# Thirteen layer norms move from blocks of their own into the blocks that use them

### What is the reference?

```python
def _layernorm(x, axis=-1, eps=1e-05):
    m = jnp.mean(x, axis=axis, keepdims=True)
    v = jnp.var(x, axis=axis, keepdims=True)
    return (x - m) / jnp.sqrt(v + eps)
```

### Which lines change?

`layer_norm` is gone. Each of its thirteen norms is now a `Norm` object in the stage of the block that uses it, and each engine's stream in that block begins with the norm's part. The streams then wait for single groups of the norm (`norm.wait`). In three places two norms follow each other in one block; the second has `before` (shared squares, no table load) and a `source` wait for each mean. The separate ScalarE table loads of blocks that use Exp or Relu are dropped, since the norm's table set is kept. The residual additions on GpSimd signal a semaphore instead of draining. `feed_forward` accumulates its second product in bank 4 instead of 6, and each semaphore set has 48 members instead of 32.

```diff
-    SIZE = 32
+    SIZE = 48
@@ class Norm
-        self.sq = st.sb(f"{tag}_squares", [D, T])
+        if before is not None:
+            squares = before.sq
+        self.sq = st.sb(f"{tag}_squares", [D, T]) if squares is None else squares
@@ Norm.tensor, mean
+            if self.source is not None:
+                self.source(pe, g)
             nc.tensor.matmul(k.ps[:, c], mean_w, self.src[:, c]).then_inc(self.mean_ready, 1)
@@ Norm.scalar
-        nc.scalar.preload_act_table_set("natural_log_exp_and_others")
+        if self.before is None:
+            nc.scalar.preload_act_table_set("natural_log_exp_and_others")
@@ Norm.add
-            self.k.nc.gpsimd.tensor_tensor(to[:, c], to[:, c], what[:, c], ALU.add)
-        pool.drain()
+            self.k.nc.gpsimd.tensor_tensor(to[:, c], to[:, c], what[:, c], ALU.add).then_inc(added, 1)
-
-def layer_norm(k, src, dst, tag, gain=None, bias=None, add_to=None, add=None, final=None):
-    with Stage(k.nc) as st:
-        norm = Norm(k, st, src, dst, tag, gain=gain, bias=bias, final=final)
-        with st.block() as block:
-            block.tensor(norm.tensor)
-            block.scalar(norm.scalar)
-            block.vector(norm.vector)
...
@@ softmax_attention (l0a, l2x)
-    if not normed:
-        layer_norm(k, k.x, k.h, tag + "_ln")
     with Stage(nc) as st:
+        norm = None if normed else Norm(k, st, k.x, k.h, tag + "_ln")
@@ its gpsimd stream
+                if norm is not None:
+                    norm.wait(pool, 0)
                 stage(0, 0, 0)
@@ its tensor stream
+                if norm is not None:
+                    norm.tensor(pe)
+                    norm.wait(pe, 0)
                 if score_bias is not None:
                     pe.wait_ge(bias_cast, count(1))
                 query(0, 0)
+                if norm is not None:
+                    norm.wait(pe, G - 1)
                 pe.wait_ge(q_sb, count(1))
                 key(0, 0)
@@ its scalar stream
-                if rel is None:
-                    nc.scalar.preload_act_table(ACT.Exp)
+                if norm is not None:
+                    norm.scalar(act)
@@ its vector stream
+                if norm is not None:
+                    norm.vector(dve)
@@ feed_forward, tensor stream
-                    m = nc.tensor.matmul(k.bank(6), chunks[i][3], final(chunks[i])[:, i % 2], start=(i == 0),
+                    m = nc.tensor.matmul(k.bank(4), chunks[i][3], final(chunks[i])[:, i % 2], start=(i == 0),
...
-                first(0, 0)
+                if norm is None:
+                    first(0, 0)
+                else:
+                    norm.tensor(pe)
+                    norm.wait(pe, 4)
+                    first(0, 0)
+                    norm.wait(pe, G - 1)
@@ l1_attn
-    layer_norm(k, k.x, k.h, "l1a_ln")
     with Stage(nc) as st:
+        l0_added = st.sem("l0f_added@pool")
+        out_norm = Norm(k, st, k.h, k.h, "l0f_ln2", gain=k.w("l0f_gamma"), bias=k.w("l0f_beta"))
+        norm = Norm(k, st, k.x, k.h, "l1a_ln", before=out_norm, source=lambda eng, g: eng.wait_ge(l0_added, count(g + 1)))
@@ l2_attn
+            norm = Norm(k, st, hs, xn, "l2a_ln2", gain=k.w("l2a_ln_w"), bias=k.w("l2a_ln_b"), before=first,
+                        source=lambda eng, g: first.wait(eng, G - 1))
@@ l3_attn
+            first = Norm(k, st, k.x, k.h, "l3a_ln")
+            norm = Norm(k, st, k.h, n, "l3a_ln1", gain=k.w("l3a_g1"), bias=k.w("l3a_b1"), before=first, source=first.wait)
@@ l3_xattn, gpsimd stream
+                    nc.gpsimd.tensor_tensor(k.x[:, c], k.x[:, c], k.h[:, c], ALU.add).then_inc(added, 1)
```

More of the change, by code:

```diff
@@ L141, with __init__ @@
 class Norm:
-    def __init__(self, k, st, src, dst, tag, gain=None, bias=None, final=None, side=None):
+    def __init__(self, k, st, src, dst, tag, gain=None, bias=None, final=None, side=None, before=None, source=None,
+                 squares=None):
         self.k, self.src, self.dst, self.gain, self.bias, self.final, self.side = k, src, dst, gain, bias, final, side
+        self.before, self.source = before, source
         (self.mean_ready, self.centred, self.squared, self.var_ready, self.logged, self.rstd_ready, self.scaled, self.normed) = st.sem(
@@ L240, in vector, with add @@
         scale(G - 1)
-    def add(self, pool, to, what):
+    def add(self, pool, to, what, added):
         with pool.Fori(0, G) as g:
@@ L749, in l0_xattn @@
     nc = k.nc
-    layer_norm(k, k.x, k.h, "l0x_ln")
     with Stage(nc) as st:
+        norm = Norm(k, st, k.x, k.h, "l0x_ln")
         (zeroed, staged, q_mm, k_mm, v_mm, q_sb, k_sb, v_sb, s_mm, mask_step, raw, masked, max_ready, s_ready, e_ready,
@@ L808, in project @@
                     m.then_inc(s_mm, 1)
+                norm.tensor(pe)
+                norm.wait(pe, 3)
                 project(0)
+                norm.wait(pe, G - 1)
                 def step(g, par, last):
@@ L895, in _, with feed_forward @@
                 turns(dve, step)
-def feed_forward(k, tag, func, chunks, target, out_bias=None, gates=None, tail=None, src=None, store=None, beside=None):
+def feed_forward(k, tag, func, chunks, target, out_bias=None, gates=None, tail=None, src=None, store=None, beside=None,
+                 norm=None, add_to=None):
     nc, n = k.nc, len(chunks)
@@ L919, in feed_forward @@
             f"h_mm@pe rest_mm@pe acted@act multiplied@dve hidden@{final_by} out_mm@pe out_done@dve").split()])
+        if norm is not None:
+            norm = Norm(k, st, *norm)
+        if add_to is not None:
+            added = st.sem(tag + "_added@pool")
         if store is not None:
@@ L955, in second @@
                             pe.wait_ge(plain_in, count(16))
-                            m = nc.tensor.matmul(k.bank(6), tail, gates.plain[:, bass.ts(g, GW)], start=False, stop=True)
+                            m = nc.tensor.matmul(k.bank(4), tail, gates.plain[:, bass.ts(g, GW)], start=False, stop=True)
                         m.then_inc(out_mm, 1)
@@ L973, in _ @@
             def _(act):
-                nc.scalar.preload_act_table(func)
+                if norm is not None:
+                    norm.scalar(act)
+                if norm is None or func is not ACT.Relu:
+                    nc.scalar.preload_act_table(func)
                 with act.Fori(0, G) as g:
@@ L1018, in _ @@
                         sp.wait_ge(beside_in, count(32 * G))
+            if add_to is not None:
+                @block.gpsimd
+                def _(pool):
+                    norm.add(pool, *add_to, added)
             @block.vector
             def _(dve):
+                if norm is not None:
+                    norm.vector(dve)
                 with dve.Fori(0, G) as g:
@@ L1039, in _ @@
                     dve.wait_ge(out_mm, count(g + 1))
+                    if add_to is not None:
+                        dve.wait_ge(added, count(g + 1))
                     if out_bias is not None:
-                        nc.vector.scalar_tensor_tensor(target[:, c], k.bank(6), out_bias, target[:, c],
+                        nc.vector.scalar_tensor_tensor(target[:, c], k.bank(4), out_bias, target[:, c],
                                                        ALU.add, ALU.add).then_inc(out_done, 1)
                     else:
-                        nc.vector.tensor_tensor(target[:, c], target[:, c], k.bank(6), ALU.add).then_inc(out_done, 1)
+                        nc.vector.tensor_tensor(target[:, c], target[:, c], k.bank(4), ALU.add).then_inc(out_done, 1)
 class Gates:
@@ L1269, in l0_ffn @@
 def l0_ffn(k):
-    layer_norm(k, k.x, k.h, "l0f_ln")
     feed_forward(k, "l0f", ACT.Relu, [(k.w(f"l0f_w1_{i}"), k.w(f"l0f_b1_{i}"), None, k.w(f"l0f_w2_{i}"), None)
-                                      for i in range(4)], k.h, out_bias=k.w("l0f_b2"))
-    layer_norm(k, k.h, k.h, "l0f_ln2", gain=k.w("l0f_gamma"), bias=k.w("l0f_beta"), add_to=k.x)
+                                      for i in range(4)], k.h, out_bias=k.w("l0f_b2"), norm=(k.x, k.h, "l0f_ln"))
 def l1_ffn(k, ema):
@@ L1358, in _ @@
                 nc.gpsimd.memset(ve[:, :, :, :], 0.0).then_inc(zeroed, 1)
+                out_norm.add(pool, k.x, k.h, l0_added)
+                norm.wait(pool, 0)
                 stage(0, 0)
@@ L1418, in value @@
                     x.then_inc(v_mm, 1)
+                out_norm.tensor(pe)
+                norm.tensor(pe)
+                norm.wait(pe, 0)
                 query(0)
+                norm.wait(pe, G - 1)
                 key(0)
@@ L1492, in invert @@
                     nc.scalar.activation(rd[:, :], rd[:, :], ACT.Exp, scale=-1.0).then_inc(rd_ready, 1)
-                nc.scalar.preload_act_table_set("natural_log_exp_and_others")
+                out_norm.scalar(act)
+                norm.scalar(act)
                 nc.scalar.mul(tiny[:, 0], k.w("c_by_h"), 1e-6)
@@ L1541, in running_sum @@
                     nc.vector.tensor_tensor(dk[:, :], qf[:, :], kc[:, :], ALU.mult).then_inc(dk_ready, 1)
+                out_norm.vector(dve)
```

(46 more changed lines are left out.)

2 lines of the change are left out of this document (removed).

### What does the profiler show before the change?

One profiled execution on the slowest core, in us unless ns is written; L12 is line 12 of the kernel. 1 busy time (PEld: TensorE's weight loads), 2 busy tenths in 40 slices (PEclk: granted clock), 3 DMA queues, 4 the chain that ended last, 5 costly groups with the idle time before them and its releaser, 6 DMA issues. The chain is left out here.

```text
span 2502.9 us, 44887 instructions
## 1 busy us (share of the span) xinstructions
PE 2156.3 (86%) x16018; PEld 1184.5 (47%) x16018; DVE 1518.5 (61%) x2054; ACT 1109.3 (44%) x1846; POOL 368.9 (15%) x336
## 2 busy tenths in 40 slices
PE   5998888886886978968878699999888888899999
PEld 2664335532663337636656344444363373344443
DVE  4996337755894352759889555555553276655555
ACT  4764456421774362656667422222554435322222
POOL 1450011011111000005445100000001111300000
PEclk8999999997997986989999899999998968999999
DMA  4000000046440810000000011111100000233333
GB/s 199 2 2 5 0 0 2 1 128 201 113 117 20 174 14 2 0 1 2 3 2 2 12 55 50 50 50 50 61 0 0 0 1 1 62 107 104 106 107 90
DMA packets 67566, 118.44 MB, mean 47 GB/s; under 512 B 23400, under 2 KB 24424, under 8 KB 66792
## 3 DMA queue, kind: packets, MB, share of 16 engines
q1 hardware_dynamic: 67440, 116.63, 15.9%
HBM read 97.14 MB, written 19.46 MB: 47 GB/s over the span
## 5 line engine op out<-in xcount | busy, mean ns | idle before, releaser
L942 PE MATMUL banks<-h_normed,weights_experts 128*128 (+1 forms) x512 | 264.3, 598 | 7.2 <-PEq L1104 7.2
L945 PE MATMUL banks<-h_normed,weights_experts 128*128 (+1 forms) x512 | 263.3, 596 | 0.0
L979 ACT ACTIVATE l2f_activated<-banks 128x512 f32<-128x512 f32 x128 | 76.4, 597 | 260.4 <-PE banks L942 260.4
L979 ACT ACTIVATE l3f_activated<-banks 128x512 f32<-128x512 f32 x128 | 76.4, 597 | 258.9 <-PE banks L942 258.9
L1029 DVE TENSOR_TENSOR l2f_multiplied<-l2f_activated,banks 128x512 f32<-128x512 f32 x128 | 88.0, 688 | 142.4 <-PE banks L945 142.3
L1029 DVE TENSOR_TENSOR l3f_multiplied<-l3f_activated,banks 128x512 f32<-128x512 f32 x128 | 87.8, 686 | 140.7 <-PE banks L945 140.7
L942 PEld LDWEIGHTS banks<-h_normed,weights_experts 128*128 128x128 f32 x512 | 97.9, 192 | 130.5 <-issue 130.5
L945 PEld LDWEIGHTS banks<-h_normed,weights_experts 128*128 128x128 f32 x512 | 98.1, 192 | 124.1 <-issue 124.1
L161 PE MATMUL banks<-x_residual,weights_first 128*128 128x512 f32 (+1 forms) x192 | 117.4, 723 | 39.5 <-DMA weights_first<-packed_first 11.5
L377 POOL TENSOR_TENSOR l2x_probs<-l2x_probs,l2x_small 128x1024 f32<-128x1024 f32 x64 | 121.7, 1902 | 145.6 <-DVE l2x_small L676 145.6
L951 PE MATMUL banks<-l2f_hidden,weights_experts 128*128 128x512 f32 x256 | 131.5, 595 | 6.0 <-DVE l2f_hidden L1036 6.0
(11 more groups left out here) (498 smaller groups left out, 4468.7 us busy)
## 6 DMA issues: line engine op xcount, KB each, us to landing
l3f_gates_spread<-l3f_gate_rows SPq DMA_DIRECT2D x128, 256.0 KB, 3.5
relative_scores<-l1r_rows SPq DMA_DIRECT2D x64, 256.0 KB, 3.9
l1x_rel<-relative_scores SPq DMA_DIRECT2D x64, 256.0 KB, 3.9
l2f_gates_spread<-l2f_gate_rows SPq DMA_DIRECT2D x64, 256.0 KB, 3.4
l1f_gates_spread<-l1f_gate_rows SPq DMA_DIRECT2D x64, 128.0 KB, 3.3
weights_shared<-packed_shared SPq DMA_DIRECT2D x1, 4255.0 KB, 23.6
l2k_toeplitz<-l2k_rows SPq DMA_DIRECT2D x16, 256.0 KB, 4.7
weights_experts<-packed_l3f SPq DMA_DIRECT2D x1, 3472.0 KB, 11.9
```

Of the source, the lines that this page charges most:

```text
L942: m = nc.tensor.matmul(k.bank(i % 2), w1, hg)
L945: nc.tensor.matmul(k.bank(2 + i % 2), w3, hg).then_inc(rest_mm, 1)
L979: ins = nc.scalar.activation(a[:, i % 2], k.bank(i % 2), func)
```

### How long did it take before?

| | before |
|---|---|
| median of 3 runs | 2499.7 us (2494.31 to 2507.28) |
| profiled execution | 2504.7 us, span 2502.9 us |
| mean granted TensorE clock | 0.923 of full speed |
| TensorE matmul (PE) busy | 2156.3 us, 86% |
| VectorE (DVE) busy | 1518.5 us, 61% |
| ScalarE (ACT) busy | 1109.3 us, 44% |
| GpSimd (POOL) busy | 368.9 us, 15% |
| L951, l2f experts' second product, x256 | 131.5 us busy, mean 595 ns |

### Faster or slower?

New time over old: 0.9868, so faster.

The changed kernel takes 2464.58 us (median of 4 runs, 2461.1 to 2467.26) against 2499.98 us (4 runs, 2494.31 to 2507.28): a ratio of 0.9868, 95% interval 0.9837 to 0.9898, or 35.4 us less. The profiled execution spans 2465.5 us (2502.9 before), at a mean granted TensorE clock of 0.928 (0.923 before).

The account below looks back on a forecast made before the run. Around a norm the kernel was taken as bound by latency, not by any engine's total work. Savings of 5.5 + 5 + 3 + 30, given as 43 us, took 2499.7 to 2457 us, range 2434 to 2475.

Parts of the forecast that it names:

- The terms of the sum: Savings at the 13 joined norm ends: 5.5, 5 and 3 us between two norms, 30 us at the other ten.
- late start behind a drained norm: At 13 block ends the norm's chain drains through TensorE, VectorE and ScalarE, and the next block must fill again.
- The seams from a norm to its user: Ten boundaries where a norm's block ended before the part using it: about 3 us saved at each, 30 us together.
- The first attention: Query product runs under the norm's tail, key product starts at 32.4 instead of 36.56 us: 4 us saved.
- The gains inside the three pairs of norms: Where one norm follows another, the second starts early: 5 to 6 us each, about 3 for one of them.
- the pair that must wait for all eight groups: The one of three boundaries between two norms with the smaller saving, about 3 us.
- Every engine meets: At the end of each norm's block all engines meet before the next block fills; 13 such ends are removed.
- The entries: Start of each joined block, with more semaphore increments per engine: about 1 us paid back at most boundaries.
- The table loads: Most ScalarE table loads between a norm and its part are dropped; no separate size given in the sum.
- The way to be slower: Moved bank or loop code slows the second expert product; 25% more in two layers adds 66 us; slower: chance 0.03.

### Why was the prediction right in its time, and where two of its terms were not?

**The main cause.** Joining a norm to the part that uses it lets TensorE's first products, and with less weight GpSimd's copies and fills, run under the norm's last groups. With blocks joined but all these starts held back until the norm's last group, the kernel took 2490.9 us against 2464.6 us with them, 26 of the 35 us gained. With TensorE's starts alone held back it took 2487.0 us, with GpSimd's alone 2472.6 us (its four runs spread by 14.5 us). The other 9 us were still gained with every norm in a block of its own again (2491.4 us), so they can't be put on the joining of the pairs of norms. In the traces of the kernels with the blocks back and with the starts held back, the ten stretches behind the norms were still 21.1 and 20.5 us shorter than before, about half of the 42.6 us that the change gained there, and the ten norms and pairs 8.8 and 1.8 us longer. One part of this is shown. Before, 52 of TensorE's semaphore increments, 0.15 us apart, stood between a norm and its part; now they stand ahead of the norm. Over the ten seams TensorE's first matmul stood 16.2 us behind the norms before and 8.1 us with the blocks back. How the rest divides between the increments of the other engines, the table loads and the clock is open.

**The forecast time.** 2457 us with a range of 2434 to 2475 was forecast, 2464.6 us was measured. The terms of the sum, 5.5, 5, 3 and 30 us, add up to 43.5 us, not 43, which changes nothing here. The direction and the mechanism "late start behind a drained norm" held.

**The seams from a norm to its user: right in size.** About 3 us net was forecast for each of ten, 30 us. The traces give 42.6 us behind the norms and take 12.3 us at the ten entries: 30.3 us net. That it comes so close is partly luck: single seams went from 1.7 us lost (layer 3 cross attention) to 6.2 us gained (layer 2 attention), and that increments leave the place behind the norm, and not only arrive ahead of it, was not in the forecast. The first attention went as worked out: the key product was put at 32.4 us and started at 32.87, though the norm ran 0.46 us later.

**The gains inside the three pairs of norms: too large.** Where one norm follows another, the second's means were to start early, for 5.5, 5 and 3 us; without their entries they gave 4.5, 2.5 and 0.2 us, 7.2 instead of 13.5, which is most of what was missing. The early means do come early: the second norm's third subtraction ahead of the layer 1 attention gained 6.6 us. But TensorE then had nothing to do for 1.93 us, its granted clock fell to 0.50 of 2.4 GHz and the next mean took 1.92 us instead of 1.02; 2.1 us of the gain had gone back by the norm's end. In the pair that must wait for all eight groups, the forecast took the whole end of a block for a cost. The trace of before has only 0.69 us there, from the end of the first norm's last scaling (905.38 + 1.01 = 906.39 us) to the next mean (907.08), and that was all there was to gain.

**"Every engine meets": a wrong weight.** The prediction named the drain and the meeting of all engines at a block's end first, and a part that starts late behind them. With all 13 blocks put back and the table loads left out the kernel took 2491.4 us; with the late starts alone and no block, 2490.9 us; in their traces the stretches behind the norms lose 21.6 and 22.1 us. The meeting's own share is small: behind the norm of the layer 1 cross attention TensorE's first matmul started 0.39 us after the norm's last VectorE operation with the block and 0.06 us after it without, 8.1 and 4.1 us over ten seams, which the times of the two kernels do not resolve.

**The entries: right, and dearer than the increments alone.** A joined block starts with more semaphore increments on each engine, and for them about 1 us was forecast to be paid back at most entries. It was 1.2 us on average, from a gain of 0.4 us to a loss of 2.8 us. The number of increments did not change (119 on TensorE in both); they moved from the seam to the norm's entry. Moved on behind the norm's last matmul, 52 of them, the kernel took 2449.8 us. The direct cost of 52 is 7.8 us, the gain was 14.8 us; the rest fits a higher granted clock (0.931 against 0.928), and at the layer 3 cross attention the first three means took 2.81 us where they had taken 4.51. No run tests the clock apart. Idle time ahead of a norm went with a lower clock in it at some entries and not at others. At the layer 3 attention the first three means took 4.51 us at a granted clock of 0.62 behind 2.76 us of idle time, and 2.81 us at 1.00 behind 1.53 us in the kernel before. The Trainium skill, "TensorE: Matmul & The Clock Gate", Part 1, has the array at 1.2 GHz when idle and at 2.4 GHz when busy. The trace agrees at that entry, but at the layer 1 attention's the same three means took 2.81 us behind 2.98 us of idle time.

**The table loads: rightly left small.** Ten loads of 1.28 us put back gave 2466.9 us, 2.3 us more. At the first attention the load stands between the norm and the query's copies and the part loses 3.5 us; over the whole kernel this is not told from the noise. The Trainium skill, "ScalarE: Activation LUTs", section "What ACT_TABLE_LOAD costs", gives about 1283 ns for the load, as measured here.

**The way to be slower: did not come.** The risk named was that the second expert product slows down with its move from bank 6 to bank 4. It takes 596 ns in bank 4 and 595 ns in bank 6.

**Left open.** How much of the early start is work under the norm's tail and how much is TensorE's clock staying up through it: at the layer 2 attention the 28 transposes took 3.23 us under the norm and 6.01 us behind it. No run parts the two. What decides whether an idle time of 2 to 3 us brings the clock down is open too.

### What carries over to other kernels?

Before pricing the end of a block, look at what the next block does first: work that needs only the first columns, or no result at all, is what a joined block gains, while the meeting of the engines alone gained nothing here that the times resolve. Whatever is put ahead of the first instruction of a chain, semaphore increments too, is best moved to where that engine waits anyway; moving 52 increments of TensorE took 14.8 us off this kernel. Between two chains of the same kind the gain can be smaller than the idle time suggests: in the pair ahead of layer 1, early work on TensorE moved its idle time to a later place, and the clock fell there.

### What did the runs show that was not expected?

- 52 semaphore increments moved on TensorE changed the time by 14.8 us, nearly twice their own 7.8 us.
- TensorE's and GpSimd's early starts cost 22.4 and 8.1 us when taken away singly (the second with a spread of 14.5 us between its runs), but 26.4 us together: where a product waits for both, as at the first attention, either one alone loses the whole seam.
- With every norm in a block of its own again the ten stretches behind the norms were still 21.1 us shorter than before: half of what is gained there needs no early start.
- The same layer 1 attention loop took 112.6 us at a granted clock of 0.94 and 106.9 us at 0.98 in two kernels that do not differ in it. A few us in one part of one profiled execution prove nothing about an edit in another part.
